# A graph layer with gathered nodes: node numbers and totals from products, folds of the last rounds spread, identity products at two places

## What was changed

SyncE no longer stores node numbers and totals. The node numbers are already formed on TensorE as a product (`base`); ScalarE now copies one row of it to `nodes`. The totals become one more small product, with an identity, and a copy. Only `mores` still goes through DRAM, after the early loads, and VectorE waits for it only in the branch that uses it. The folds of batch 45, done in the last batch before, go into the two batches ahead of it. TensorE does 6 identity products ahead of the first picks and 16 ahead of the closing products.

```diff
+EARLY = 6
+LAST = 16
...
             load_picks(0)
-            sp.wait_ge(s_spanw, 3)
-            sp.dma_start(node_table.rearrange("(r k) -> r k", k=HALF), span_node[:, :]).then_inc(s_spand, 16)
-            sp.dma_start(more_table.rearrange("(r k) -> r k", k=HALF), span_more[:, :]).then_inc(s_spand, 16)
-            sp.dma_start(total_table.rearrange("(r k) -> r k", k=1), span_total[:, :]).then_inc(s_spand, 16)
             load_picks(1)
             load_features(1)
-            sp.wait_ge(s_spand, 48)
-            sp.dma_start(nodes[:, :], node_table.rearrange("(a k) -> a k", a=1)).then_inc(s_span, 16)
-            sp.dma_start(mores[:, :], more_table.rearrange("(a k) -> a k", a=1)).then_inc(s_span, 16)
-            sp.dma_start(totals[:, :], total_table.rearrange("(a k) -> a k", a=1)).then_inc(s_span, 16)
             load_picks(2)
             for c in range(2, EAB):
                 load_features(c)
+            sp.wait_ge(s_spanw, 2)
+            sp.dma_start(more_table.rearrange("(r k) -> r k", k=HALF), span_more[:, :]).then_inc(s_spand, 16)
+            load_picks(PIXB)
+            sp.wait_ge(s_spand, 16)
+            sp.dma_start(mores[:, :], more_table.rearrange("(a k) -> a k", a=1)).then_inc(s_span, 16)
...
+            def keep_nodes(k, part):
+                act.wait_ge(s_rel, k + 1)
+                nc.scalar.activation(nodes[:, part], base[k][0:1, :], ACT.Copy).then_inc(s_nodes, 1)
+
             hidden(1, 0)
+            hidden(1, 1)
+            keep_nodes(0, slice(0, FIRST))
+            act.wait_ge(s_total, 1)
+            nc.scalar.activation(totals[:, :], sums[0][0:1, 0:NH], ACT.Copy).then_inc(s_totals, 1)
             distances(1)
             hots(1)
-            hidden(1, 1)
...
+                    if n == 0 and j == 2:
+                        keep_nodes(1, slice(FIRST, NT))
...
+            def keep_warm(bank, times):
+                for _ in range(times):
+                    nc.tensor.matmul(bank[:, 0:P], ident[:, :], ident[:, :], start=True, stop=True)
...
             hidden(0, 1)
+            keep_warm(sums[0], EARLY)
             pe.wait_ge(s_tables, 2)
...
+                if j == 3:
+                    pe.wait_ge(s_spanw, 3)
+                    nc.tensor.matmul(sums[0][0:1, 0:NH], span_total[:, :], ident[0:NH, 0:NH], start=True, stop=True).then_inc(s_total, 1)
...
+            pe.wait_ge(s_totals, 1)
             for n in range(NB):
...
             messages(NR - 1)
+            keep_warm(sums[0], LAST)
...
             def folds_in(n):
-                if n < 3:
+                if n < 3 or n == NB - 1:
                     return []
-                b = n - 3
-                return [(b, t) for t in range(TB)]
+                first = (n - 3) * TB
+                tiles = range(first, first + TB)
+                if n == NB - 3:
+                    tiles = range(first, first + TB + HALF)
+                if n == NB - 2:
+                    tiles = range(first + HALF, first + 2 * TB)
+                return [(f // TB, f % TB) for f in tiles]
```

More of the change, by code:

```diff
@@ L108, in gnn_layer @@
 def gnn_layer(nc, x, edge_t, dst_edge, src_edge, pick_src, dst_rows, w1_rows, w2_rows, root_rows, close_rows, rows,
-              floor_rows, marks, x_table, pick_table, node_table, more_table, total_table, out):
+              floor_rows, marks, x_table, pick_table, more_table, out):
     fp32, i32, fp16 = mybir.dt.float32, mybir.dt.int32, mybir.dt.float16
@@ L156, in gnn_layer @@
         span_more = sb("span_more", [NH, HALF], i32)
-        span_total = sb("span_total", [NH, 1], i32)
+        span_total = sb("span_total", [NH, 1])
         nodes = sb("nodes", [1, NT], i32)
@@ L235, in gnn_layer @@
         s_diag = sem("s_diag")
+        s_nodes = sem("s_nodes")
+        s_total = sem("s_total")
+        s_totals = sem("s_totals")
         s_rootd = sem("s_rootd")
@@ L352, in _ @@
                 load_features(c)
+            sp.wait_ge(s_spanw, 2)
[3 more added lines that the diff above has]
+            sp.dma_start(mores[:, :], more_table.rearrange("(a k) -> a k", a=1)).then_inc(s_span, 16)
             for n in range(PIXB, NB):
-                load_picks(n)
+                if n > PIXB:
+                    load_picks(n)
                 if (n - PIXB) % (CHUNK * HALF // TB) == CHUNK * HALF // TB - 1:
@@ L361, in _ @@
             sp.wait_ge(s_table, 32)
-            sp.wait_ge(s_span, 48)
+            sp.wait_ge(s_span, 16)
             for i, part in enumerate(PARTS):
@@ L571, in add_up @@
                     pe.wait_ge(s_rel, g)
+                    pe.wait_ge(s_nodes, g)
                 if t == first and g >= SUMB:
@@ L678, in _ @@
                 if n == 0:
-                    pe.wait_ge(s_span, 48)
                     pe.wait_ge(s_rootc, 1)
@@ L870, in fold_further @@
                 with dve.If(as_windows(dve, windows)):
+                    dve.wait_ge(s_span, 16)
                     if folds:
@@ L958, in _ @@
                     dve.wait_ge(s_rel, 2)
-                    dve.wait_ge(s_span, 48)
+                    dve.wait_ge(s_nodes, 2)
+                    dve.wait_ge(s_totals, 1)
                     dve.wait_ge(s_zero, 2)
@@ L1066 @@
     pick_table = nc.dram_tensor("pick_table", (2, NB, PICK_ROW), mybir.dt.float16, kind="Internal").ap()
-    node_table = nc.dram_tensor("node_table", (NT,), mybir.dt.int32, kind="Internal").ap()
     more_table = nc.dram_tensor("more_table", (NT,), mybir.dt.int32, kind="Internal").ap()
-    total_table = nc.dram_tensor("total_table", (NH,), mybir.dt.int32, kind="Internal").ap()
     out = nc.dram_tensor("out", (P, WINS, C), mybir.dt.float32, kind="ExternalOutput").ap()
-    gnn_layer(nc, x_table=x_table, pick_table=pick_table, node_table=node_table, more_table=more_table,
-              total_table=total_table, out=out, **aps)
+    gnn_layer(nc, x_table=x_table, pick_table=pick_table, more_table=more_table, out=out, **aps)
     got = np.asarray(run(nc, [arrays], core_ids=[0]).results[0]["out"]).reshape(P, WINS, C)
```

## The computation

```python
h = jnp.maximum(_layernorm(x), 0.0)
# the layer, on h:
hid = jax.nn.silu(edge_attr @ W1 + b1)                   # (E, 64)
We = (hid @ W2 + b2).reshape(-1, 16, 16)
msg = jnp.einsum('ei,eio->eo', h[src], We)
summed = jax.ops.segment_sum(msg, dst, num_segments=3125)
cnt = jax.ops.segment_sum(jnp.ones_like(dst), dst, num_segments=3125)
out = summed / jnp.maximum(cnt, 1.0)[:, None] + h @ root + bias
out = _layernorm(out, ln_w, ln_b)
return x + jax.nn.silu(out + h)
```

## Where the time went without the edit

| | before |
|---|---|
| time, median of 3 (us) | 507.24 |
| the profiled execution's own time (us) | 508.1 |
| its span in the trace (us) | 506.3 |
| TensorE (PE) busy | 454.6 us, 90% |
| VectorE (DVE) busy | 383.3 us, 76% |
| ScalarE (ACT) busy | 299.4 us, 59% |
| GpSimd (POOL) busy | 341.5 us, 67% |
| mean granted TensorE clock | 0.951 |

### One profiled run, no edit

One profiled execution on the slowest core, in us unless ns is written; L12 is line 12 of the kernel. 1 busy time (PEld: TensorE's weight loads), 2 busy tenths in 40 slices (PEclk: granted clock), 3 DMA queues, 4 the chain that ended last, 5 costly groups with the idle time before them and its releaser, 6 DMA issues.

```text
span 506.3 us, 13385 instructions
## 1 busy us (share of the span) xinstructions
PE 454.6 (90%) x4713; PEld 383.2 (76%) x4713; DVE 383.3 (76%) x1289; ACT 299.4 (59%) x443; POOL 341.5 (67%) x336
## 2 busy tenths in 40 slices
PE   1607999999999999999999999999999999999753
PEld 0406888888888888888888888888888778888553
DVE  6604678888888887888788778778778778697665
ACT  4107666666666666667657567567566657564502
POOL 0477777777777777778777778777777777780000
PEclk9956899999999999999999999999999999999955
DMA  5366444343333433342333334224324222000000
GB/s 160 85 89 187 130 119 102 85 123 81 113 95 79 115 73 102 72 117 65 86 82 75 91 65 103 74 56 104 63 55 94 48 58 49 8 7 3 2 2 17
DMA packets 29694, 39.68 MB, mean 78 GB/s; under 512 B 8428, under 2 KB 15095, under 8 KB 29614
## 3 DMA queue, kind: packets, MB, share of 16 engines
q1 hardware_dynamic: 17632, 34.79, 24.3%
q0 software_dynamic: 10400, 2.68, 7.0%
q10 hardware_dynamic: 1582, 1.18, 0.8%
HBM read 37.93 MB, written 0.70 MB: 76 GB/s over the span
## 4 chain that ended last, share of the span: by engine, by line
PE 67%; DVE 15%; issue 7%; DMA 4%; DVEq 3%; SPq 3%; ACT 1%
PE picked L555 27%; PE sums L576 22%; PE hps L536 9%; PE zps L597 7%; DVE acc L851 5%; DVE mx L800 4%; DMA pix<-pick_table 3%; DVE prod L827 2%; SPq L316 2%; DVE hot L787 1%; PE hps L693 1%; PE picked L693 1%; DVEq L843 1%; DVEq L295 1%; DMA prod<-pick_src 1%
## 5 line engine op out<-in xcount | busy, mean ns | idle before, releaser
L388 POOL DMA_INDIRECT mx<-x_table,src_sb x325 | 340.3, 1047 | 114.8 <-issue 98.8
L555 PE MATMUL picked<-pick_hi,hot 128*128 128x208 f16 x918 | 187.2, 258 | 21.2 <-DVE mx L800 17.1
L576 PE MATMUL sums<-prod,hid 128*65 128x80 f32 (+8 forms) x1568 | 190.5, 261 | 0.0
L555 PE MATMUL picked<-pick_lo,hot 128*128 128x208 f16 x918 | 186.2, 257 | 0.0
L800 DVE TENSOR_REDUCE mx<-picked 128x32 f32<-128x416 f32 (+1 forms) x241 | 136.0, 565 | 42.0 <-PE picked L555 40.9
L436 ACT ACTIVATE s_sb<-sums 65x480 f32<-65x480 f32 (+5 forms) x206 | 108.1, 534 | 94.2 <-PE sums L576 90.0
L576 PEld LDWEIGHTS sums<-prod,hid 128*65 128x65 f32 x1568 | 160.7, 139 | 1.6 <-issue 0.6
L555 PEld LDWEIGHTS picked<-pick_hi,hot 128*128 128x128 f16 x918 | 91.2, 99 | 58.6 <-issue 32.8
L851 DVE TENSOR_TENSOR acc<-z_sb,acc 128x4 f32 (+8 forms) x784 | 110.6, 166 | 28.8 <-DVE acc L851 15.0
L827 DVE TENSOR_TENSOR prod<-mx,within 128x512 f32<-128x512 f32 (+8 forms) x98 | 106.0, 1082 | 21.6 <-DMA mx<-x_table,src_sb 14.3
L555 PEld LDWEIGHTS picked<-pick_lo,hot 128*128 128x128 f16 x918 | 91.2, 99 | 2.2 <-issue 0.3
(11 more groups left out here) (89 smaller groups left out, 79.2 us busy)
## 6 DMA issues: line engine op xcount, KB each, us to landing
pix<-pick_table SPq DMA_DIRECT2D x20, 320.0 KB
pix<-pick_table SPq DMA_DIRECT2D x21, 288.0 KB
pix<-pick_table SPq DMA_DIRECT2D x20, 287.5 KB
pix<-pick_table SPq DMA_DIRECT2D x21, 258.8 KB
mx<-x_table,src_sb POOLq DMA_INDIRECT x325
ea<-edge_t SPq DMA_DIRECT2D x48, 66.0 KB
pix<-pick_table SPq DMA_DIRECT2D x6, 256.0 KB
pix<-pick_table SPq DMA_DIRECT2D x6, 230.0 KB
```

The source lines that it names most:

```text
L388: pool.indirect_dma_start(out=mx[:, n % MXB * TB + t, :], out_offset=None, in_=x_table, in_offset=bass.IndirectOffsetOnAxis(ap=src_sb[:, a ...
L555: last = nc.tensor.matmul(to, hot[n % HOTB][:, c, at:at + P], part[:, c, :, :], start=(c == 0 and part is pick_hi), stop=(c == 1 and part ...
L576: last = nc.tensor.matmul(sums[g % SUMB][0:HX, (t - first) * cols:(t - first + 1) * cols], hid[:, n % HB * TB + t, :], product(n)[:, t, :, ...
```

## Forecast, written ahead of the run

The prediction took TensorE and GpSimd's gather chain as nearly full in the loop, with some 4.5 us of slack over GpSimd. Start, folds and clock gave 507.2 - 3.5 - 3.5 - 3.5 = 496.7 us, range 492.5 to 501.5.

## On the chip

The kernel now needs 0.55% more time.

The changed kernel took 510.34 us (median of 12 runs, 508.66 to 512.35), the kernel before beside it 507.99 us (12 runs). The ratio is 1.0055, with a 95% interval of 1.004 to 1.007: slower by about 2.8 us by the ratio (2.35 us by the medians), where 496.7 us was forecast. The loss is well under 2%, but clear of the noise.

A forecast was written before the change was run, and what follows sets the result against it.

The forecast's parts named there:

- The gathers' last end fixed at 457.2 us, slack of 4.5 us: Loop: GpSimd's gathers start at 18.1 us and end at 457.2 us whatever TensorE does, leaving some 4.5 us of slack.
- The table store loses 0.5 us to the early pick rows: Start: earlier pick rows may compete with the table store that releases the first gather; 0.5 us taken off.
- The work of the start begins 10 us sooner: Start: with stores out of the pick rows' way, TensorE can begin some 10 us sooner; GpSimd does not.
- The 9.27 us of issue: Start: SyncE queue's issue said to be stuck 9.27 us behind three small stores ahead of the next pick rows.
- 3.5 us of gain from the start: Start: only about 4 us of TensorE's lead reach the end; less 0.5 us for the table store, gain 3.5 us.
- 3.5 us from the folds: End: 16 folds move ahead, the last 48 can start about 4 us earlier; gain about 3.5 us.
- 3.5 us from the clock at the end: End: identity products bridge most idle time before the closing products, 11.3 us at half clock; 3.5 us counted.
- The clock falls again during the closing products: End: clock expected to fall again on the way, as products of 17 columns never brought it back in 11 us.
- The way to a slower time: Start: early bulk loads delay table store and gathers by over 10 us, about 509 us; chance of slower 0.03.
- The six early identity products and the totals product cost nothing: The six early products and the totals product lie under waits for transfers: nothing counted.

## Afterwards

### Why the prediction was wrong

The main cause of the loss is the chain of 325 gathers on GpSimd, which in the kernel before was off the path by a few microseconds and in the changed kernel sets the end. The prediction took the end of this chain as fixed, whatever the other engines do; that step failed. Its last gather ends at 467.4 us instead of 457.2 us, and the first product of the last batch, which needs it, starts at 468.9 us instead of 463.7 us. Two things made it late:

- It starts at 22.6 us instead of 18.1 us, as the store of the node table (11.06 us for its second half) shares the transfers with pick rows that are now issued earlier. With the pick rows of batch 1 and all behind them held in the SyncE queue until the table was stored, the first gather started at 17.5 us and the time was level with the kernel before (ratio 1.0006, 0.9987 to 1.0025). Its last gather still ended at 464.4 us, 7.2 us later than in the kernel before, so the later start is only a part. Under "Issuing engines are not separate DMA queues" the Trainium skill's page "DMA: Bandwidth & Descriptors" says that transfers from any engine run on the same 16 DMA engines and interleave; the store was issued by ScalarE and the pick rows by SyncE, and this trace agrees.
- It runs longer. A gather that begins inside a product on VectorE lasts until 0.8 us after the product's end. What the gathers took over 0.945 us each, the length of an undisturbed one, rose from 33.1 to 39.0 us, nearly all of the rise after 300 us (16.5 to 22.1 us), where VectorE had caught up with the gathers. With the VectorE products of batches 32 to 48 each split into two operations of half the size, and nothing else changed, the kernel took 501.1 us (ratio to the kernel before 0.9889, 0.9865 to 0.9913) where the changed kernel has 1.0055, and its last gather ended at 457.2 us.

Point by point:

- *The gathers' last end fixed at 457.2 us, slack of 4.5 us, with an estimated 2 us for the last one to land.* The slack was read nearly right: in the kernel before the first product of batch 48 stood 6.6 us behind its last gather, and the changed kernel does with 1.5 us, which makes 5.1 us of slack. That the end of the gathers stays where it is "whatever TensorE does" was the step that failed, together with the next one: it moved by 10.3 us, 4.5 us of it by the start and 5.8 us by longer gathers. Their durations were taken as a constant, 340.3 us of work, though they depend on what VectorE does when each begins.
- *The table store loses 0.5 us to the early pick rows.* Named, and mis-sized: the first gather began 4.5 us later, and 5.1 us came back with the pick rows held. The 0.5 us was worked out from no row. The profile before shows the table's landing as what releases the first gather, and the diff moves the next loads to the moment of that store: 640 KB of pick rows for batch 1 alone, beside a table of 197 KB.
- *The work of the start begins 10 us sooner.* The first product ran 4.2 us sooner, at 33.14 us for 37.30 us. It needs the five gathers of batch 0. The fifth began 4.5 us later, at 27.8 us for 23.3 us, and the product came 5.4 us behind it for 14.0 us. With the pick rows held until the table was stored it ran at 29.05 us, 8.2 us sooner. The pick rows of batch 1 were issued 12.9 us sooner: SyncE had stood from 10.7 to 21.9 us, waiting for the numbers that the three stores were to carry. The 9.27 us of issue that the forecast went by are those of feature rows, which stand behind these pick rows in the queue.
- *3.5 us of gain from the start.* In its place a loss: with the change of the start alone the kernel took 513.4 us, 1.3% over the kernel before.
- *3.5 us from the folds and 3.5 us from the clock at the end.* With the moved folds and the 16 identity products put into the kernel before, and nothing of the start, the time was 504.25 us beside 506.59 us, a gain of 0.4% and not of 7 us. From the last product of batch 48 to the closing the changed kernel takes 13.8 us for 17.5 us before: 3.7 us, where 3.5 us was forecast. But the moved folds stand on VectorE between the two products of batch 48, 18 folds for 12, and the two products are now 7.1 us apart for 5.2 us: 1.9 us given back.
- *The clock falls again during the closing products.* Right as to direction, and early. At their start the granted clock was full, after the 16 identity products and 1.9 us of idling; it fell to half of it about 2 us into them, though TensorE stayed at work. The closing products took 10.1 us for 11.2 us, so 1.2 us was gained, not 3.5 us.
- *The way to a slower time.* The prediction named it, bulk loads that delay the table store and the gathers, at 509 us and with a chance of 0.03. Its condition was a delay of over 10 us; 4.5 us was enough, as the gathers also grew longer by 5.8 us. That its 509 us lies near the 510.3 us measured is luck.
- *The six early identity products and the totals product cost nothing.* No run isolates them.

What stays open is why the gathers grew rather than shrank once VectorE waited for them. From 300 us on, the products of the changed kernel lengthened gathers by 0.63 us each (20.9 us over 33 products), before by 0.48 us (15.2 us over 32). Three kernels with whole products and such waits (the changed one, the same without the change of the end, and the one with the pick rows held back) lie at 0.63 to 0.70 us, the two without waits (the kernel before, as it was and with the change of the end) at 0.48 us. A product that waits starts at a fixed distance from the run of gathers, and so do those that follow it; that this distance was an unlucky one here is argued, not shown.

### What to carry to other kernels

An engine with no waits in its row and a fixed start is a second path of its own: before its slack is spent, look at what releases its first instruction, and at what the change will put beside that transfer. Do not take the durations of such a path as constant: sort its instructions by what the other engine was doing when each began. Where a short path must pass a long operation, two half operations cost VectorE 0.07 us here (1.69 us for 1.62 us), and with all products split the longest gather took 1.41 us for 2.24 us. It paid only where it was done in the stretch in which the gathers were waited for: 501.1 us for 508.9 us.

### What the runs showed of the hardware

- An indirect gather's instruction on GpSimd takes 0.945 us alone. Begun during a two-input fp32 product on VectorE it lasts until about 0.82 us after the product's end, up to 2.24 us in all in the changed kernel; begun just before one it is not lengthened. With more than 0.15 us of the product left, this held for 72 of 72 gathers in the changed kernel, within 0.03 us. In the kernel before it held for 73 of 75; the two that it missed began 0.02 and 0.03 us into a product and were not lengthened. The products do not grow: from 400 us on those of one size took the same time within 0.02 us, whether they began during a gather or not.
- The granted clock at the end, from the view by stretches (us, then busy us and instructions of PE, PEld, DVE, ACT and POOL, then the clock as a share of 2.4 GHz, the DMA share, GB/s). First the changed kernel:

```profile
484.10:488.00 3.90, 3.85 (x36) 3.65 (x32) 3.46 (x24) 1.80 (x3) 0.00 (x0) 1.00 0.00 2
488.00:489.80 1.80, 0.00 (x0) 0.00 (x0) 1.76 (x7) 0.00 (x0) 0.00 (x0) 1.00 0.00 0
489.80:492.00 2.20, 2.15 (x17) 2.08 (x18) 2.20 (x3) 0.00 (x0) 0.00 (x0) 0.98 0.00 0
492.00:494.00 2.00, 1.94 (x10) 1.83 (x10) 0.44 (x1) 0.00 (x0) 0.00 (x0) 0.50 0.00 0
494.00:497.00 3.00, 3.00 (x16) 3.00 (x16) 2.29 (x7) 0.00 (x0) 0.00 (x0) 0.50 0.00 0
```

Then the kernel before:

```profile
478.70:481.00 2.30, 0.00 (x0) 0.00 (x0) 2.30 (x15) 1.80 (x3) 0.00 (x0) 1.00 0.00 0
481.00:483.00 2.00, 0.00 (x0) 0.00 (x0) 1.93 (x14) 0.00 (x0) 0.00 (x0) 0.50 0.00 0
...
486.40:492.00 5.60, 5.57 (x27) 5.60 (x27) 2.62 (x3) 0.00 (x0) 0.00 (x0) 0.50 0.01 3
492.00:497.70 5.70, 5.67 (x27) 5.56 (x27) 2.66 (x8) 0.30 (x1) 0.00 (x0) 0.50 0.00 0
```

Products of 17 columns kept TensorE busy for nearly all of each stretch and yet neither brought the clock back from 1.2 to 2.4 GHz in 11 us nor held it there: in the changed kernel it fell while they ran.
